# Two transformer layers on one core: who copies the attention results out of PSUM, and where the side work of the second attention stands

**Profiler page.** How to read it: one execution, slowest core, us unless ns; L and a number is a source line. 1 busy time by engine, 2 the same in 40 slices (tenths; PEclk the granted TensorE clock), 3 DMA queues, 4 the chain that set the end, 5 groups by cost and what they waited for, 6 DMA issues and landing times.

```text
span 743.7 us, 11819 instructions
## 1 busy us (share of the span) xinstructions
PE 630.2 (85%) x4348; PEld 282.7 (38%) x4348; DVE 389.9 (52%) x935; ACT 506.9 (68%) x621; POOL 241.3 (32%) x270
## 2 busy tenths in 40 slices
PE   3399899689985578998998879799999999699994
PEld 1123333224433112331221213121167678478882
DVE  2852511674765652354340644920069976877573
ACT  2488799577673479678899868989954554335552
POOL 5452634222134010211200013330044754356563
PEclk9689999889997599999999989999999999989997
DMA  4230013300002510000010660000020000000000
GB/s 153 76 98 2 1 45 100 88 2 1 1 2 56 134 39 1 1 0 1 1 26 24 171 201 2 1 1 1 1 57 1 1 1 1 0 15 15 2 15 14
DMA packets 18580, 25.15 MB, mean 34 GB/s; under 512 B 3352, under 2 KB 10392, under 8 KB 18520
## 3 DMA queue, kind: packets, MB, share of 16 engines
q1 hardware_dynamic: 17016, 21.07, 9.9%
q0 software_dynamic: 640, 2.10, 1.0%
q10 hardware_dynamic: 864, 1.20, 0.7%
HBM read 6.40 MB, written 1.05 MB: 10 GB/s over the span
## 4 chain that ended last, share of the span: by engine, by line
PE 53%; issue 20%; DVE 11%; ACT 10%; POOL 4%; DMA 1%; DVEq 0%; POOLq 0%; ACTq 0%
PE ps L1342 18%; ACT prob L612 10%; PE ps L1317 10%; PE ps L1375 4%; PE ps L1377 4%; PE ps L1376 4%; PE ps L1413 2%; PE ps L1416 2%; PE ps L1414 2%; PE ps L1420 2%; PE ps L1270 1%; DVE h L935 1%; PE ps L1239 1%; DVE h L902 1%; POOL h_lo L426 1%
## 5 line engine op out<-in xcount | busy, mean ns | idle before, releaser
L612 ACT ACTIVATE prob<-ps 128x1024 f32<-128x1024 f32 x400 | 383.1, 1027 | 79.7 <-PE ps L1317 78.5
L1342 PE MATMUL ps<-prob,v_cur 128*32 128x256 f32 (+2 forms) x2304 | 242.8, 489 | 33.3 <-issue 30.6
L1317 PE MATMUL ps<-qaug,kaug 64*128 64x512 bf16 (+3 forms) x896 | 158.0, 375 | 42.4 <-DMA qaug<-shT 20.4
L426 POOL TENSOR_TENSOR h_lo<-h,h_hi 128x512 fp32r<-128x512 f32 x78 | 103.3, 1325 | 127.2 <-ACT h_hi L631 81.9
L1317 PEld LDWEIGHTS ps<-qaug,kaug 64*128 64x128 bf16 x896 | 38.5, 93 | 229.0 <-ACT prob L612 159.5
L446 POOL TENSOR_SCALAR_AFFINE_SELECT prob<-prob 128x256 f32<-128x256 f32 x128 | 55.7, 454 | 131.9 <-ACT prob L612 130.2
L860 DVE COPY o_all<-ps 128x512 f32<-128x512 f32 x32 | 22.1, 690 | 145.0 <-PE ps L1342 144.8
L624 ACT ACTIVATE gate_act<-ps 128x512 f32<-128x512 f32 x72 | 43.2, 601 | 73.8 <-PE ps L1377 73.7
L1342 PEld LDWEIGHTS ps<-prob,v_cur 128*32 128x32 f32 x2304 | 52.2, 109 | 108.1 <-issue 91.9
L1375 PE MATMUL ps<-xT_hi,moe_hi 128*128 128x512 f32 x144 | 58.0, 403 | 5.5 <-DVE h L902 4.8
L935 DVE TENSOR_TENSOR h<-gate_act,ps 128x512 f32<-128x512 f32 x72 | 49.3, 685 | 24.0 <-PE ps L1377 21.1
(11 more groups left out here) (169 smaller groups left out, 688.5 us busy)
## 6 DMA issues: line engine op xcount, KB each, us to landing
kaug<-kpart SPq DMA_DIRECT2D x48, 96.0 KB
qaug<-qpart SPq DMA_DIRECT2D x48, 96.0 KB
moe_raw<-in_moe SPq DMA_DIRECT2D x18, 192.0 KB, 4.0
ctxT<-o_all SPq DMA_DIRECT2D x8, 256.0 KB, 3.4
denT<-o_all POOLq DMA_DIRECT2D x8, 256.0 KB, 4.7
kaug<-kpart SPq DMA_DIRECT2D x24, 64.0 KB
x<-in_x SPq DMA_DIRECT2D x2, 512.0 KB, 5.7
out<-x SPq DMA_DIRECT2D x4, 256.0 KB, 2.3
```

The costliest lines, as they stand in the source:

```text
L426: nc.gpsimd.tensor_tensor(h_lo[:, r, :], h_32[:, r, :], h_hi[:, r, :].bitcast(F32), ALU.subtract)\
L612: nc.scalar.activation(prob[:, g % RING, :, :], ps[:, 2 * (g % SB):2 * (g % SB) + 2, :], ACT.Exp, scale=SCALE[LAYER[i]]).then_inc(sem("exp ...
L1317: last = nc.tensor.matmul(ps[:, buf + a, col:col + count], kaug[half, p, kt * P:(kt + 1) * P], qaug[half, p, first:first + count], start=T ...
L1342: last = nc.tensor.matmul(ps[j:j + VW, O_BANK, col:col + count], v_cur[:, (PAIRS * i + p) % 3, kt, a, :], prob[:, (BASE[i] + p * n + chunk ...
```

**Old kernel.**

| | us |
|---|---|
| measured, median of 3 | 746.36 (744.89 to 746.95) |
| the profiled execution | 745.45, its span 743.7 |
| busy: TensorE, ScalarE, VectorE, GpSimd | 630.2, 506.9, 389.9, 241.3 |
| exp of a chunk, ScalarE, x400 | mean 1.027 |
| ScalarE from a PSUM bank, 128x512, x72 (L624) | mean 0.601 |
| VectorE copy of the result bank, x32 (L860) | mean 0.690 |
| eight value matmuls of a causal pair, steady stretch / behind a hold | 0.64 / 1.08 |
| end of attention 0 to 160 us of the span: granted clock | 0.87 |
| 160 to 224 us (rest of attention 1) | 0.97 |
| 224 to 250 us (between attention 1 and 2) | 0.68 |
| 493 to 543 us (end of attention 3), TensorE 45.9 and ScalarE 49.4 busy of 50 | 1.00 |

**Task.**

```python
x = x + layernorm(attn0(layernorm(x)))       # causal, 16 heads of 8, scale 1/sqrt(8)
x = x + layernorm(ffn0(layernorm(x)))        # silu(x Wg) * (x Wu), then Wd, hidden 384
x = x + layernorm(attn1(layernorm(x)))       # not causal, gated weights, scale 1/sqrt(128)
x = x + layernorm(moe(layernorm(x)))         # 2 shared experts, 4 of 16 routed experts of 128

# an attention
dots = einsum("bhid,bhjd->bhij", q, k) * scale
ctx = einsum("bhij,bhjd->bhid", softmax(dots), v)
out = ctx.reshape(b, n, h * d) @ Wo + bo

# a layernorm
(x - mean(x)) / sqrt(var(x) + 1e-5)
```

**Patch.** ScalarE copies the result bank for all eight pairs of attention 1, for pairs 0, 1 and 3 of attention 2 and pairs 0 and 3 of attention 3 (`TAKEN_BY_ACT`). It does so behind the exp of the third chunk of the next pair, and behind the last exp for the last pair; VectorE then waits for that copy in place of making it, and goes on to load the values of a later pair. In attention 1 the projections move two slots later, the transposes for the feed-forward and its items two slots earlier, and the preparation of attention 2 begins at slot 70 in place of 84 (84 lies behind the last slot, 71). Its residual and norm steps are asked for at earlier pairs, and the norm ahead of attention 2 gets its inverse deviation from Newton steps on VectorE in place of a power on GpSimd.

```diff
--- before.py
+++ after.py
@@ -119,12 +119,13 @@
 NB = 3
 GROUPS = ((0, 2), (2, 5), (5, 8))
 AUG_STEP = 8
+TAKEN_BY_ACT = {0: (), 1: range(PAIRS), 2: (0, 1, 3), 3: (0, 3)}
 V_STEP = 4
 
-PROJECT = {1: (14, 18), 2: (6, 10), 3: (13, 17)}
-TURN = {1: (38, 40), 2: (32, 34), 3: (38, 40)}
-ITEMS_AT = {1: 43, 2: 38}
-PREP = {1: 25, 2: 84, 3: 84}
+PROJECT = {1: (16, 20), 2: (6, 10), 3: (13, 17)}
+TURN = {1: (36, 38), 2: (32, 34), 3: (38, 40)}
+ITEMS_AT = {1: 41, 2: 38}
+PREP = {1: 25, 2: 70, 3: 84}
 BOUND_AT, FLAG_AT = 16, 21
 ROUTER_AT = 44
 COMB_AT = 66
@@ -462,8 +463,7 @@
             def beside_second():
                 yield LAG + 1
                 store_heads(pool, 0, 1, denT, sem("den_stored"))
-                yield PREP[2]
-                inverse_deviation()
+                yield PREP[2] + 6
                 split_k(2)
 
             nc.gpsimd.memset(kaug[:, :, :].rearrange("p h t -> p (h t)").bitcast(F32), ONES_BF16).then_inc(sem("aug_init"), 1)
@@ -601,18 +601,30 @@
                 yield ROUTER_AT + 5
                 router_tanh(0, 6)
 
+            def take_results(i, p):
+                if p == 0:
+                    act.wait_ge(sem("ctx_stored"), 16 * STORES * i)
+                    act.wait_ge(sem("den_stored"), 16 * STORES * i)
+                act.wait_ge(sem("pv_done"), BASE[i] + (p + 1) * len(score_chunks(CAUSAL[LAYER[i]])))
+                nc.scalar.activation(o_all[:, p, :], ps[:, O_BANK, :], ACT.Copy).then_inc(sem("o_taken"), 1)
+
             def attention(i, side):
                 turn = next(side, None)
                 for k in range(CHUNKS_OF[i]):
                     g = BASE[i] + k
+                    n = len(score_chunks(CAUSAL[LAYER[i]]))
                     act.wait_ge(sem("scores_ready"), g + 1)
                     if g >= RING:
 
                         act.wait_ge(sem("pv_done"), g - RING + 1)
                     nc.scalar.activation(prob[:, g % RING, :, :], ps[:, 2 * (g % SB):2 * (g % SB) + 2, :], ACT.Exp,
                                          scale=SCALE[LAYER[i]]).then_inc(sem("exp_done"), 1)
+                    if k >= n and k % n == 2 and k // n - 1 in TAKEN_BY_ACT[i]:
+                        take_results(i, k // n - 1)
                     if turn is not None and k >= turn:
                         turn = next(side, None)
+                if PAIRS - 1 in TAKEN_BY_ACT[i]:
+                    take_results(i, PAIRS - 1)
                 for _ in side:
                     pass
 
@@ -753,14 +765,13 @@
                 if statistics:
                     moments(xn[:, b * TB:(b + 1) * TB, :])
                 inverse_deviation(by_power[0])
-                yield pair_at(i, k + 5)
+                one, two, three = (3, 6, 10) if i == 1 else (5, 9, 14)
+                yield pair_at(i, k + one)
                 add_scaled(b * TB)
-                yield pair_at(i, k + 9)
+                yield pair_at(i, k + two)
                 moments(x[:, b * TB:(b + 1) * TB, :])
-                if by_power[1] and i == 1:
-                    yield PAIRS
                 inverse_deviation(by_power[1])
-                yield pair_at(i, k + 14)
+                yield pair_at(i, k + three)
                 apply_norm(stage, b)
 
             def true_maximum(i):
@@ -852,12 +863,15 @@
                     .then_inc(sem("v_loaded"), 1)
 
             def evacuate(i, p):
-                if p == 0 and i:
-
-                    dve.wait_ge(sem("ctx_stored"), 16 * STORES * i)
-                    dve.wait_ge(sem("den_stored"), 16 * STORES * i)
-                dve.wait_ge(sem("pv_done"), BASE[i] + (p + 1) * len(score_chunks(CAUSAL[LAYER[i]])))
-                nc.vector.tensor_copy(o_all[:, p, :], ps[:, O_BANK, :]).then_inc(sem("o_taken"), 1)
+                if p in TAKEN_BY_ACT[i]:
+                    dve.wait_ge(sem("o_taken"), PAIRS * i + p + 1)
+                else:
+                    if p == 0 and i:
+
+                        dve.wait_ge(sem("ctx_stored"), 16 * STORES * i)
+                        dve.wait_ge(sem("den_stored"), 16 * STORES * i)
+                    dve.wait_ge(sem("pv_done"), BASE[i] + (p + 1) * len(score_chunks(CAUSAL[LAYER[i]])))
+                    nc.vector.tensor_copy(o_all[:, p, :], ps[:, O_BANK, :]).then_inc(sem("o_taken"), 1)
                 pair = PAIRS * i + p + 3
                 if pair < PAIRS * INSTANCES and (pair // PAIRS == i or CHAINED[i]):
                     load_v(pair)
@@ -1094,7 +1108,7 @@
                 power = i == 2
                 yield from residual_and_norm("ffn", b, PROJECT[i][1] + 2, i, (power, power))
                 yield from feed_forward(i, ITEMS_AT[i])
-                yield from residual_and_norm("attn1", b, ITEMS_AT[i] + UP_SLOTS[i][5] + 7, i, (power, True), statistics=False)
+                yield from residual_and_norm("attn1", b, ITEMS_AT[i] + UP_SLOTS[i][5] + 7, i, (power, power), statistics=False)
                 yield from prepare(i + 1, PREP[i + 1], i)
                 if not CHAINED[i]:
                     for p in range(3):
```

**Predicted.** The prediction took ScalarE as pacing the non-causal attentions, TensorE nearly the second, both stopped by the single result bank; 10.5 + 4.5 + 13 = 28 us off 746.4 gave 718.4 us, likeliest 718.5, range 710 to 731.

**After the run.** Run time went down by 4.1%.

The changed kernel took 715.78 us (median of 4, 715.28 to 716.28), the one before 746.65 us (median of 4); the ratio is 0.959, interval 0.9572 to 0.9608. That is 30.9 us less, 28 were forecast, and it lies in the range.

What follows compares the result with a forecast made beforehand.

Steps and rivals of the forecast that it cites:

- 10.5, 4.5 and 13 us: Savings forecast in attention 1, behind it up to attention 2, and in attentions 2 and 3 together.
- the discount: Attentions 2 and 3: 14.5 us lowered to 13, as slots reached earlier may find VectorE's products a little late.
- idle times of 4.26, 2.15, 7.26 and 2.64 us: ScalarE's idle times in attentions 2 and 3, 16.3 us together, taken as gain; four copies give back 2.4.
- the fifth: Fifth copy moved to ScalarE in attentions 2 and 3; claimed to gain perhaps 1 us.
- 15 us for holds and slow matmuls: Attention 1: TensorE's holds, 10.2 us together, plus lower-clock matmuls behind each; start of the 10.5 us saving.
- that charge of 4.5 us: Attention 1: 1.5 us of remaining waits and 3 us of late exps, taken off the 15 us.
- The wait of 4.05 us and the 2.14 us of transposes: TensorE behind attention 1: wait for normalized input, and its transposes; both go, less a copy, about 4.5 us.
- The way to the other side: Every hold returns at later projections, transposes and feed-forward, and 13 copies of 0.6 us stay: 754 us; slower 0.02.
- 1.6 us a hold: Attention 1: matmuls behind each hold run at the lower clock, eight in 1.08 us against 0.64.

Runs made afterwards that it cites:

- the first four experiments: ScalarE copies alone, 716.95 us; slots alone with VectorE copies, 741.91; changed kernel with nine more ScalarE copies, 716.51; kernel before with one copy moved, 739.3.

**Why the prediction was right, and which terms were off.**

A slot is the time of one chunk of scores; attention 1 is the causal attention of the second batch, attentions 2 and 3 are the non-causal ones.

**Main cause.** The result bank of attention is single, and each pair's values wait until it has been copied. VectorE reached some of these copies late, behind the reciprocals, statistics and inverse deviation of its side work in its own order, and TensorE, in order too, then also held back the scores on which ScalarE lives. With ScalarE's copies alone and every slot as before, the kernel took 716.95 us, against 745.8 before and 715.78 with the whole change. So the copies bring 28.8 us. All moved slots and Newton steps together add about 1.2 (1.4 by the profiles of attention 1 and the stretch behind it), at the edge of what the runs tell apart: the ratios to the kernel before are 0.961 and 0.959, and their intervals overlap. Without the copies the same moves, the projections excepted, took the kernel from 745.8 to 741.91 us, so the two parts don't simply add up.

The longest hold before, ahead of the second pair of attention 3, TensorE and then VectorE:

```profile
421.93 1.06 PE L1342 MATMUL ps<-prob,v_cur 128*32 128x512 f32 x8
...
430.54 1.93 PE L1342 MATMUL ps<-prob,v_cur 128*32 128x512 f32 x8 [5.81 <-issue]
```

```profile
424.51 0.69 DVE L888 TENSOR_TENSOR xn<-ps,rows 128x512 f32<-128x512 f32 x1 [1.37 <-PE ps L1384]
...
429.54 0.17 DVE L713 SCALAR_TENSOR_TENSOR ln<-mv,ln 128x8 f32<-128x8 f32 x1 [1.78 <-POOL ln L407]
429.75 0.69 DVE L860 COPY o_all<-ps 128x512 f32<-128x512 f32 x1
```

The pair's values ended at 422.99 us, and the copy began at 429.75. In these 6.8 us VectorE wasn't even busy throughout: with the copy behind it in order, it waited 1.37 us for TensorE's projection and 1.78 us for GpSimd. By the Trainium skill (PSUM — Partial Sum Buffer, section Engine vs sequencer instructions) the queues of ScalarE, VectorE and GpSimd are strictly first in, first out; the trace agrees, as this copy's input was ready 6.8 us before its turn came.

**It is lateness, not the engine.** Moving a single copy, that of the first pair of attention 3, from VectorE to ScalarE took the kernel to 739.3 us and attention 3 from 135.24 to 128.82 us, near the 6.7 us that follow from ScalarE's idle time of 7.26 us less one copy. Nine further copies moved, of which seven had not been late, made attentions 2 and 3 longer by 2.4 us. So it doesn't pay to have ScalarE copy as such. No run let VectorE itself make the late copies in time, by side work placed behind them; that this would do as well is not shown.

**The total is closer than its parts.** By stage 10.5, 4.5 and 13 us were forecast, and the profiles gave 8.6, 6.0 and 15.4: misses of -1.9, +1.5 and +2.4 us that in part cancel. The sum of 28 stands against 29.2 us of span and 30.9 of the medians.

**Attention 2 and 3: 13 us predicted, 15.4 measured; the mechanism right, the discount not needed.** The prediction read ScalarE's idle times of 4.26, 2.15, 7.26 and 2.64 us, took off four copies, and added 1 us for the fifth. Its terms give 14.9 us (16.3 less 2.4, plus 1), not the 14.5 it states. It kept 13 for fear that slots reached earlier would find VectorE's products late. The two attentions gave 7.06 and 8.32 us. Idle time of the engine that sets the pace was the right measure there: TensorE had no new wait for the norm or the feed-forward's input.

**Attention 1: 10.5 us predicted, 8.6 measured, by two terms that missed in opposite ways.** The copies alone shortened it by 12.2 us (104.02 to 91.81). The prediction had taken 15 us for holds and slow matmuls, and off it 3 us for exps that come late behind a copy and 1.5 us for remaining waits. The copies alone gave 8.3 us of TensorE's idle time and 4.0 us of its busy time, so that charge of 4.5 us was some 1.7 too high. What was seen is 0.42 to 0.50 us ahead of the new pair's values, no more than the 0.52 and 0.59 us of the undisturbed pairs before, and 0.23 us ahead of the next scores. Against that, the other moves cost 3.6 us inside the attention (91.81 to 95.45), a term that the sum for this stage did not have: eight transposes came in, some 1.2 us, and the input of the feed-forward was asked for two slots earlier, where TensorE waited 1.50 us for the norm; about 1 us isn't assigned. With the feed-forward back at its old slots this wait went, and one of 2.25 us came at slot 70, for the input of the next attention, at 716.02 us. So with the preparation inside the attention the chain of residual, statistics, Newton steps and norm is awaited at one place or the other, and the feed-forward's slots only choose which. The size of the miss depends on the profile too: another one, in which attention 1 ran as in the kernel before, had 106.08 us for it, and against that the whole change gave 10.6 us, just what was forecast.

**Behind attention 1: 4.5 us predicted, 6.0 measured.** The wait of 4.05 us and the 2.14 us of transposes left this stretch, as the prediction said; less a copy that is 5.6 us by its own terms, and it doesn't say what makes them 4.5. From the start of the last copy to the first matmul of the keys it was 5.86 us before and 1.14 after, 4.7 us less, so the figure was near. The term it lacked is the clock: the four matmuls that make the keys took 3.46 us before and 1.98 us after, and the granted clock of the stretch rose from 0.68 to 0.82. About 1 us of this comes with the copies alone (25.02 to 24.03), although TensorE waited 4.08 us and made the same transposes there first. The keys before, and with the copies alone:

```profile
230.01 3.46 PE L1270 MATMUL ps<-xnT,aw 128*128 128x512 f32 x4
```

```profile
217.68 2.47 PE L1287 MATMUL ps<-xnT,aw 128*128 128x512 f32 x4
```

So the wait just ahead of the keys is not the whole reason for the slow ones; what else is stays open.

**The way to the other side** was that each hold would return a few slots later, where the same VectorE work is awaited. In the changed kernel one came back, as the 1.50 us at slot 36, and only where a slot had been moved to meet it; with the copies alone none did. VectorE is busy for only 64 of the 95.5 us of attention 1, which fits with an engine that is late at single points and not short of time.

**What to carry to other kernels.**

Where one engine hands a resource back (a bank, a buffer) and has side work in the same queue, look for the waits at that hand-over and not at its busy share; give the hand-over to an engine that passes it in time, and only at the places where it is late, since elsewhere it only costs time on the engine that sets the pace, here 0.34 us a copy in attention 2. Price such a move by the idle time of the pacing engine behind each late hand-over, less the copy. Work that is moved from behind a stage into it costs time there, here 3.6 us for 5.0 gained behind it, and belongs in the sum with a cost of its own.

**What the runs showed that was not expected.**

- Holds cost twice. The prediction had this term, at 1.6 us a hold; its size is new. In attention 1 the copies alone took 8.3 us of TensorE's idle time (13.1 to 4.8) and 4.0 us of its busy time (91.05 to 87.02 for the same 914 matmuls recorded), 1.3 us a hold, as the granted clock went from 0.93 to 1.00. Behind a hold there are stretches in which eight value matmuls take 1.08 us, the level of 1.2 GHz, and otherwise they take 0.64, that of 2.4 GHz. Windows of the run with the copies alone:

```profile
119.90:211.70 91.80, 87.02 (x914) 35.37 (x910) 57.58 (x172) 74.10 (x85) 26.65 (x65) 1.00 0.14 39
```

- The scatter went with the holds. The kernel before lay between 742.65 and 748.11 us in 13 runs beside the first four experiments, and the one with a single copy moved, which keeps the other holds, spread over 3.1 us in four. The kernels without long holds lay within 1.0 us each in four runs (715.28 to 716.28 changed, 716.81 to 717.35 with the copies alone). That the clock behind the holds makes this scatter is likely but wasn't tested. With the slots moved and VectorE's copies, the six runs of 740.51 to 742.38 us had a mean granted clock of 0.950 to 0.953, and the four of 744.18 to 744.74 us one of 0.946 to 0.948. The two lengths of attention 1 before (104.02 and 106.08 us) had 0.93 and 0.92.
